# Causal selection of attention weights on GpSimd instead of mask products on TensorE, and one more item in the denominators' products

## The chip, the core and the metric

The kernel runs on one NeuronCore of a Trainium2 chip. A core has TensorE (PE, the matrix engine), VectorE (DVE), ScalarE (ACT), GpSimd (POOL) and the queue that issues transfers (SP); each works through its own list of instructions in order, and they wait for one another on semaphores. The metric is device time in microseconds, from the first to the last instruction of one execution; a lower time is better.

## The reference

The input is x, 2 x 2048 rows of 512. Every row is normalised; then one branch is attention and the other a gated feed-forward net with ternary weights.

```
xn = layernorm(x)
s  = attention(layernorm(xn) * ln_g + ln_b)      # 16 heads of 32, causal, f32
     scores = where(causal, q @ k.T / sqrt(32), -inf);  A = softmax(scores);  s = (A @ v) @ Wo + bo
g  = silu(square(relu(xn @ tern(w_fc).T)) @ tern(w_proj).T)    # hidden 1280
out = x + s * g
```

A query may see only keys at or before its own place: this is what the masks, and in the changed kernel the selects, bring about.

## The kernel before, in words

A first block (`front_block`, about 350 us) normalises the rows and makes queries, keys and values, each float split in a head and a tail of 16 bits. The change touches only the constants that GpSimd sets up at its start (lines 339 to 353).

The second block (`attend_block`) is attention, with the feed-forward net, the output projection and the row maxima of later groups woven in between. A quad is four heads of one batch (8 quads, numbered from 0). A group is a quad with 512 queries, g = 0 to 3 (32 groups; in the last quad they run 3, 2, 1, 0). An item of a group is one key tile of 128 keys: a group has 4g full items (keys 0 to 4g - 1) and then the four key tiles on the diagonal, in three items of 512, 384 and 256 + 128 columns, since queries ahead of a key tile are left out. Keys are counted within the group: g = 3 has keys 0 to 15 in 15 items, of which 12 to 15 are on the diagonal. A quad has 36 items, all quads 288.

The order of the work is written out by hand. Every engine runs a loop over steps n, one item each. At step n:

- TensorE makes the scores of item n + 2 (`scores`, line 1150; keys by queries, in three PSUM banks `st_ps`), two heads at a time, then `weighted(n)` (line 1189), the product of the values with the weights of item n, four heads beside each other in `o_ps`. Between them stand products of row maxima (line 108), of the feed-forward net (lines 1252 and 1268), and in later steps the output projection (line 1237). On the diagonal each score product is followed by a product of 128 columns, `mask_kq` with the unit matrix `identb`, that adds -1e30 above the diagonal (line 1170).
- ScalarE takes the exponential of the scores of item n + 2 into the ring `w32`, which holds six items (line 1329), and does the feed-forward net's relu, square and 16-bit head.
- GpSimd adds item n + 1 to the running sum `acc` (`add`, line 1397, 128 x 2048 elements), if its key is among the summed ones: keys 1 to 4, 1 to 8 and 1 to 10 for g = 1, 2 and 3 (`summed_keys`). It also makes the feed-forward net's remainders `s_tl` (line 1403), multiplies and splits the outputs (lines 1408, 1412), and gates the projected rows of the first 16 output tiles (lines 1417, 1419). From step 268 on, with no maxima left, VectorE does the sums (line 1502).
- VectorE takes the row maxima out of the PSUM ring `mx_ps` (lines 116 and 118), the reciprocals and the last steps of the output.

After the last item of a group TensorE makes the denominators (`denominators`, line 1207): a product of ones with `acc` (line 1217) and one with each item that is not in `acc` (line 1221). GpSimd's first sum of the next group waits for these. ScalarE may write an item over the one six steps before it only when its product and its sum are done.

Of the kernel before, what the change touches and what calls it, by code (L numbers as in the profile page):

```python
# [22 lines left out]
F32 = mybir.dt.float32  # L23
F16 = mybir.dt.float16
# [4 lines left out]
P = 128  # L29
# [8 lines left out]
G = 512  # L38
# [152 lines left out]
def front_block(nc, x, ins, qk_dram, v_dram, xf_dram, kept):  # L191
# [5 lines left out]
    with ExitStack() as ctx:  # L197
# [61 lines left out]
        with nc.Block() as block:  # L259
# [78 lines left out]
            def _(pool):  # L338
                nc.gpsimd.memset(kept["ident32"][:], 0.0).then_inc(s_zero, 1)
                nc.gpsimd.memset(ones[:], 1.0).then_inc(s_zero, 1)  # L340
                for t in (kept["ident16"], kept["identb"], kept["mask_kq"], kept["mask_qk"], minus16):
                    nc.gpsimd.memset(t[:], 0.0).then_inc(s_zero, 1)
                nc.gpsimd.memset(kept["half"][:], -0.5).then_inc(s_zero, 1)
                pool.wait_ge(s_zero, 8)
                for t in (kept["ident32"], kept["ident16"], kept["identb"]):
                    nc.gpsimd.affine_select(out=t[:], in_=t[:], compare_op=ALU.not_equal, fill=1.0, base=0,
                                            pattern=[[-1, P]], channel_multiplier=1).then_inc(s_ones, 1)
                nc.gpsimd.affine_select(out=minus16[:], in_=minus16[:], compare_op=ALU.not_equal, fill=-1.0, base=0,
                                        pattern=[[-1, P]], channel_multiplier=1).then_inc(s_ones, 1)
                nc.gpsimd.affine_select(out=kept["mask_kq"][:], in_=kept["mask_kq"][:], compare_op=ALU.is_ge, fill=-BIG,  # L350
                                        base=0, pattern=[[1, P]], channel_multiplier=-1).then_inc(s_ones, 1)
                nc.gpsimd.affine_select(out=kept["mask_qk"][:, G - P:G], in_=kept["mask_qk"][:, G - P:G], compare_op=ALU.is_ge, fill=-BIG,
# [330 lines left out]
            def _(pe):  # L683
# [91 lines left out]

                pe.wait_ge(s_ones, 6)
                pe.wait_ge(ld_vec, 80)
# [137 lines left out]
def summed_keys(g):  # L915

    return JT * g + (0, 1, 1, -1)[g]

# [13 lines left out]
ADDED = sums_after()  # L932
QUIET = step_of_round(NR - 1) + 1

def attend_block(nc, x, qk_dram, v_dram, xf_dram, gate_dram, o_dram, out, kept):
# [3 lines left out]
    with ExitStack() as ctx:  # L940
# [54 lines left out]
        s_av, s_oc = sem("s_av"), sem("s_oc")  # L995
        s_add = sem("s_add")
        s_turn, s_taken = sem("s_turn"), sem("s_taken")
# [8 lines left out]
        with nc.Block() as block:  # L1006
# [135 lines left out]
            def _(pe):  # L1142
# [7 lines left out]
                def scores(n, half):  # L1150

                    u = n // NI
                    k, g, parts, _ = ITEMS[n]
                    if half == 0 and n in GROUP_START:
                        if k >= FIRST_QUERIES:
                            pe.wait_ge(ld_q[k % Q_RING], query_loads(k))
                        if k >= 2:
                            pe.wait_ge(ld_m[k % Q_RING], row_stores(k))
                        if n % NI == 0 and u:
                            pe.wait_ge(ld_k[u % 2], key_loads(u))  # L1160
                    for h in (2 * half, 2 * half + 1):
                        if HQ * n + h >= 3:
                            pe.wait_ge(s_exp, HQ * n + h - 2)
                        for key, q0, at in parts:
                            to = st_ps[:, (HQ * n + h) % 3, at:at + G - q0]
                            diagonal = key >= JT * g
                            last = nc.tensor.matmul(to, kb[0:98, u % 2, h, key * P:(key + 1) * P], qc[0:98, k % Q_RING, h, q0:G],  # L1167
                                                    start=True, stop=not diagonal)
                            if diagonal:
                                last = nc.tensor.matmul(to[:, 0:P], kept["identb"][:], kept["mask_kq"][:], start=False, stop=True)  # L1170
                        last.then_inc(s_st, 1)
# [17 lines left out]
                def weighted(n):  # L1189
# [7 lines left out]
                    if n in GROUP_START:  # L1197
                        pe.wait_ge(s_oc, k)
                    pe.wait_ge(s_exp, HQ * n + HQ)
                    for key, q0, at in parts:  # L1200
                        for h in range(HQ):
# [182 lines left out]
            def _(pool):  # L1384
                nc.gpsimd.memset(ones[:], 1.0).then_inc(s_set, 1)

                def add(n):
                    k, g, parts, _ = ITEMS[n]
                    pool.wait_ge(s_exp, HQ * n + HQ)
                    if parts[0][0] == 1:  # L1390
                        if k:
# [28 lines left out]

                for n in range(-1, N + TAIL):
                    if n + 1 < N:
                        _, g, parts, _ = ITEMS[n + 1]
                        if 0 < parts[0][0] < summed_keys(g) and n + 1 < QUIET:
                            add(n + 1)
# [10 lines left out]
            def _(dve):  # L1436
# [56 lines left out]
                def add(n):  # L1493
                    k, g, parts, _ = ITEMS[n]
                    dve.wait_ge(s_exp, HQ * n + HQ)
                    if parts[0][0] == 1:
                        dve.wait_ge(s_turn, TURN["sums", k - 1] + 1)
# [50 lines left out]
def build(nc, X, ln_g, ln_b, Wq, bq, Wk, bk, Wv, bv, Wo, bo, w_fc, w_proj, out):  # L1548

    with ExitStack() as ctx:  # L1550
        def sb(name, shape, dt):
            return ctx.enter_context(nc.sbuf_tensor(name, shape, dt))
        kept = dict(
            ident32=sb("ident32", [P, P], F32), ident16=sb("ident16", [P, P], F16), identb=sb("identb", [P, P], BF16),
            mask_kq=sb("mask_kq", [P, P], BF16), mask_qk=sb("mask_qk", [P, G], BF16),
            half=sb("half", [P, JT], F32), ones_dh=sb("ones_dh", [P, DH], F32),
# [40 lines left out]
```

## Time and profile before

| what | us |
|---|---|
| three timed runs, median (lowest to highest) | 1643.23 (1642.2 to 1646.56) |
| the profiled execution, device time | 1643.05 |
| its span | 1641.3 |
| TensorE busy | 1584.3 (97%) |
| VectorE busy | 1165.6 (71%) |
| GpSimd busy | 1055.8 (64%) |
| ScalarE busy | 937.4 (57%) |
| mask products (line 1170), shown busy | 97.5 |
| GpSimd's sums (line 1397), busy | 743.8 |

Busy shares are an average over stages. The chain is the work that ended last, followed back from the end of the span: each piece is what released the next one.
### The profile page before, as it was taken

To read this page: it belongs to the slowest core of one execution; us is meant where nothing else is said; L and a number is where in the kernel's file an instruction comes from. 1 tells how busy PE (TensorE), PEld (TensorE's weight loads), DVE (VectorE), ACT (ScalarE), POOL (GpSimd) and SP (SyncE) were. 2 spreads that over 40 slices of the span, in tenths; PEclk is the share of its full clock that TensorE was granted. 3 is DMA by queue.
4 is the path that set the end of the run, shared out by engine and by line. 5 is a ranking of instruction groups with operands and counts; after the bars stand their busy time and mean duration, and the time that the engine had idled before them with its cause. 6 is when DMAs were issued, how large, how long until landed. Compare 5 with 4: busy or idle time off the path is not lost.

```text
span 1641.3 us, 28715 instructions
## 1 busy us (share of the span) xinstructions
PE 1584.3 (97%) x10753; PEld 730.1 (44%) x10753; DVE 1165.6 (71%) x2499; ACT 937.4 (57%) x1941; POOL 1055.8 (64%) x551
## 2 busy tenths in 40 slices
PE   6899998999999999999999999999999999998998
PEld 3455554444444443444444444444444444443433
DVE  6674535558877877877787777767776877675657
ACT  4355332336675776768576766655675657565640
POOL 2223334106994999599589949895989599885200
PEclk9899999989999999999999999999999999999999
DMA  5555453460003111211311032123213322211225
GB/s 200 173 154 195 132 171 109 128 177 25 27 24 104 36 31 49 69 43 37 102 34 35 20 98 94 63 66 115 81 43 94 88 81 69 77 40 65 84 84 180
DMA packets 118307, 143.44 MB, mean 87 GB/s; under 512 B 8580, under 2 KB 84376, under 8 KB 118168
## 3 DMA queue, kind: packets, MB, share of 16 engines
q1 hardware_dynamic: 118168, 141.60, 27.7%
q8 instruction: 86, 1.41, 0.4%
q14 instruction: 53, 0.43, 0.1%
HBM read 83.63 MB, written 57.67 MB: 86 GB/s over the span
## 4 chain that ended last, share of the span: by engine, by line
PE 59%; POOL 14%; DVE 3%; issue 2%; ACT 0%; DMA 0%; SPq 0%; POOLq 0%; DVEq 0%; ACTq 0%
PE o_ps L1203 13%; POOL acc L1397 12%; PE mx_ps L108 11%; PE st_ps L1167 11%; PE ff_ps L1268 7%; PE ff_ps L1252 6%; PE mx_ps L1221 4%; PE mx_ps L1237 4%; PE st_ps L1170 2%; PE mx_ps L1217 1%; DVE mx L118 1%; DVE den L1471 1%; POOL o L1408 1%; POOL s_tl L1403 0%; DVE acc L1502 0%
## 5 line engine op out<-in xcount | busy, mean ns | idle before, releaser
L1329 ACT ACTIVATE w<-st_ps 128x512 f32<-128x512 f32 (+1 forms) x1152 | 596.1, 572 | 380.6 <-PE st_ps L1167 209.6
L1397 POOL TENSOR_TENSOR acc<-acc,w 128x2048 f32<-128x2048 f32 x142 | 644.1, 4536 | 5.7
L118 DVE TENSOR_REDUCE mx<-mx_ps 128x1 f32<-128x512 f32 x752 | 502.7, 685 | 128.4 <-PE mx_ps L108 120.4
L108 PE MATMUL mx_ps<-kb,qc 96*128 96x512 f16 (+2 forms) x1232 | 422.4, 352 | 3.1 <-PEq L259 1.6
L1167 PE MATMUL st_ps<-qc,kb 98*128 98x512 f16 (+3 forms) x1280 | 355.7, 351 | 8.3 <-ACT w L1329 8.1
L1203 PE MATMUL o_ps<-w,vq 128*32 128x512 f32 (+3 forms) x2560 | 294.9, 542 | 0.0
L116 DVE CUSTOM_DVE_ANT_0 mx_ps<-mx_ps,mask_qk 128x128 f32<-128x128 f32 x480 | 235.7, 495 | 56.3 <-PE mx_ps L108 53.6
L1403 POOL TENSOR_TENSOR s_tl<-q,s_hd 128x256 f16<-128x256 f32 x160 | 112.8, 708 | 222.9 <-ACT s_hd L1358 222.8
L108 PEld LDWEIGHTS mx_ps<-kb,qc 96*128 96x128 f16 x1232 | 117.6, 97 | 212.7 <-DVE mx L118 68.3
L1167 PEld LDWEIGHTS st_ps<-qc,kb 98*128 98x128 f16 x1280 | 118.6, 99 | 163.1 <-ACT w L1329 90.9
L1252 PE MATMUL ff_ps<-xf,fc_T 128*128 128x256 f16 x1280 | 189.0, 272 | 0.0
L1252 PEld LDWEIGHTS ff_ps<-xf,fc_T 128*128 128x128 f16 x1280 | 123.0, 97 | 54.0 <-issue 0.2
L391 POOL TENSOR_SCALAR qk_head<-qk 128x512 f16<-128x512 f32 x64 | 45.6, 717 | 127.0 <-ACT qk L454 113.8
L1268 PE MATMUL ff_ps<-proj_T,s_hd 128*128 128x512 f16 x320 | 122.4, 383 | 5.0 <-POOL s_tl L1403 4.9
L1268 PE MATMUL ff_ps<-proj_T,s_tl 128*128 128x512 f16 x320 | 122.1, 382 | 0.0
L1397 POOL TENSOR_TENSOR acc<-w 128x2048 f32<-128x2048 f32 x22 | 99.7, 4530 | 31.9 <-PE mx_ps L1221 31.9
L1471 DVE RECIPROCAL den<-den 128x128 f32<-128x128 f32 x128 | 118.5, 937 | 0.0
L454 ACT ACTIVATE qk<-pjs,qk_bias,unscale 128x512 f32<-128x512 f32 x64 | 49.6, 776 | 113.4 <-PE pjs L773 108.4
L559 DVE TENSOR_TENSOR qk_tail<-qk,qk_head 128x512 f16<-128x512 f32 x64 | 46.9, 737 | 79.8 <-POOL qk_head L391 79.7
L1203 PEld LDWEIGHTS o_ps<-w,vq 128*32 128x32 f32 x2560 | 53.8, 108 | 103.0 <-issue 83.8
L1170 PE MATMUL st_ps<-mask_kq,identb 128*128 128x128 bf16 x512 | 97.5, 222 | 0.0
L1349 ACT ACTIVATE r<-ff_ps 128x256 f32<-128x256 f32 x160 | 61.3, 383 | 55.9 <-PE ff_ps L1252 55.8
(159 smaller groups left out, 1835.9 us busy)
## 6 DMA issues: line engine op xcount, KB each, us to landing
xin<-in_L_attn_X SPq DMA_DIRECT2D x8, 1024.0 KB, 7.7
qk_split<-qk_head SPq DMA_DIRECT2D x64, 128.0 KB
qk_split<-qk_tail SPq DMA_DIRECT2D x64, 128.0 KB
v_split<-v SPq DMA_DIRECT2D x32, 256.0 KB, 4.5
qc<-qk_split SPq DMA_DIRECT2D x32, 256.0 KB, 3.9
vq<-v_split SPq DMA_DIRECT2D x16, 512.0 KB, 5.2
xf<-xf_split SPq DMA_DIRECT2D x16, 512.0 KB, 4.1
gate<-g SPq DMA_DIRECT2D x32, 256.0 KB, 2.2
```

The lines of the kernel that those rows point to most:

```text
L108: return nc.tensor.matmul(bank[:, 0:w], q[0:96, h, i * P:(i + 1) * P], k[0:96, h, 0:w], start=True, stop=True)
L116: return nc.vector.tensor_tensor_reduce(bank[:, 0:w], bank[:, 0:w], kept["mask_qk"][:, G - w:G], 1.0, -BIG, ALU.add, ALU.max, mx[:, k % 2, ...
L118: return nc.vector.tensor_reduce(mx[:, k % 2, c, JT * h + i:JT * h + i + 1], bank[:, 0:w], AX.X, ALU.max)
L1167: last = nc.tensor.matmul(to, kb[0:98, u % 2, h, key * P:(key + 1) * P], qc[0:98, k % Q_RING, h, q0:G], start=True, stop=not diagonal)
L1170: last = nc.tensor.matmul(to[:, 0:P], kept["identb"][:], kept["mask_kq"][:], start=False, stop=True)
L1203: last = nc.tensor.matmul(o_ps[d, q0:G], vq[:, key, d], w32[:, n % W_RING, h, at:at + G - q0], start=(key == 0), stop=(key == JT * g + JT ...
L1252: last = nc.tensor.matmul(ff_ps[:, 0:FT], kept["fc_T"][:, k, m * P:(m + 1) * P], xf[:, t, k], start=(k == 0 and t == 0), stop=(k == KT - 1 ...
L1268: last = nc.tensor.matmul(ff_ps[:], w[:, m, t * P:(t + 1) * P], kept["proj_T"][:, m], start=(m == 0 and w is s_hd), stop=(m == HT - 1 and ...
L1329: nc.scalar.activation(w32[:, n % W_RING, h, 0:cols], st_ps[:, (HQ * n + h) % 3, 0:cols], ACT.Exp, scale=SCALE).then_inc(s_exp, 1)
L1397: nc.gpsimd.tensor_tensor(acc[:], first[:], w32[:, n % W_RING], ALU.add).then_inc(s_add, 1)
L1403: nc.gpsimd.tensor_tensor(s_tl[:, m], q32[:, m % 2], s_hd[:, m], ALU.subtract).then_inc(s_sl, 1)
L1471: nc.vector.reciprocal(den[:, k % 2, c], den[:, k % 2, c]).then_inc(s_rec, 1)
```

## The change

Four things change. TensorE's mask product is gone, and with it the two constants that it read. In its place GpSimd runs an `affine_select` on the exponentials of each diagonal key tile, in place in `w32`, over four heads of 128 queries, that writes zero where the key lies after the query (`causal`, 128 instructions). TensorE's `weighted` waits for that select (`s_causal`) in diagonal items. `summed_keys` goes from (0, 1, 1, -1) to (0, 0, 0, -1) above 4g: keys 1 to 3, 1 to 7 and 1 to 10 are summed in `acc`, and the 512-column diagonal item of g = 1 and g = 2 becomes part of the denominators' products. `CAUSAL_AT` puts the select of item n at GpSimd's step n - 2, or n - 3 for key 12 of g = 3, ahead of that step's sum.

```diff
@@ front_block, gpsimd @@
-                for t in (kept["ident16"], kept["identb"], kept["mask_kq"], kept["mask_qk"], minus16):
+                for t in (kept["ident16"], kept["mask_qk"], minus16):
...
-                nc.gpsimd.affine_select(out=kept["mask_kq"][:], in_=kept["mask_kq"][:], compare_op=ALU.is_ge, fill=-BIG,
-                                        base=0, pattern=[[1, P]], channel_multiplier=-1).then_inc(s_ones, 1)
...
 def summed_keys(g):
-    return JT * g + (0, 1, 1, -1)[g]
+    return JT * g + (0, 0, 0, -1)[g]
...
+def masked_tiles():
+    done, count = {}, 0
+    for n in range(N):
+        _, g, parts, _ = ITEMS[n]
+        count += sum(key >= JT * g for key, _, _ in parts)
+        done[n] = count
+    return done
+
+MASKED = masked_tiles()
+CAUSAL_AT = {n - (3 if ITEMS[n][1] == NG - 1 and ITEMS[n][2][0][0] == JT * (NG - 1) else 2): n for n in range(N) if ITEMS[n][2][0][0] >= JT * ITEMS[n][1]}
...
@@ tensor, scores @@
-                            diagonal = key >= JT * g
                             last = nc.tensor.matmul(to, kb[0:98, u % 2, h, key * P:(key + 1) * P], qc[0:98, k % Q_RING, h, q0:G],
-                                                    start=True, stop=not diagonal)
-                            if diagonal:
-                                last = nc.tensor.matmul(to[:, 0:P], kept["identb"][:], kept["mask_kq"][:], start=False, stop=True)
+                                                    start=True, stop=True)
...
@@ tensor, weighted @@
                     pe.wait_ge(s_exp, HQ * n + HQ)
+                    if parts[0][0] >= JT * g:
+                        pe.wait_ge(s_causal, MASKED[n])
...
@@ gpsimd @@
+                def causal(n):
+                    _, g, parts, _ = ITEMS[n]
+                    pool.wait_ge(s_exp, HQ * n + HQ)
+                    for key, q0, at in parts:
+                        tile_ = w32[:, n % W_RING, :, at:at + P]
+                        nc.gpsimd.affine_select(out=tile_, in_=tile_, compare_op=ALU.is_ge, fill=0.0, base=0,
+                                                pattern=[[0, HQ], [1, P]], channel_multiplier=-1).then_inc(s_causal, 1)
...
-                for n in range(-1, N + TAIL):
-                    if n + 1 < N:
+                for n in range(-2, N + TAIL):
+                    if n in CAUSAL_AT:
+                        causal(CAUSAL_AT[n])
+                    if 0 <= n + 1 < N:
                         _, g, parts, _ = ITEMS[n + 1]
                         if 0 < parts[0][0] < summed_keys(g) and n + 1 < QUIET:
                             add(n + 1)
```

GpSimd's queue in a group with g = 2, before (`acc` is the running sum, `w` the ring of weights; s_exp comes from the exponentials):

```order
L1397 TENSOR_TENSOR acc<-w 128x2048 [waits s_turn,s_exp]
L1412 TENSOR_TENSOR o_hl<-o,o_hl 128x512 [waits s_oh]
L1397 TENSOR_TENSOR acc<-acc,w 128x2048 [waits s_add,s_exp] x4
L1408 TENSOR_TENSOR o<-o,den 128x512 [waits s_oc,s_rec]
L1397 TENSOR_TENSOR acc<-acc,w 128x2048 [waits s_add,s_exp] x3
L1412 TENSOR_TENSOR o_hl<-o,o_hl 128x512 [waits s_oh]
L1403 TENSOR_TENSOR s_tl<-q,s_hd 128x256 [waits s_f2,s_sh]
```

And the same place after the change:

```order
L1430 TENSOR_TENSOR o<-o,den 128x512 [waits s_oc,s_rec]
L1419 TENSOR_TENSOR acc<-acc,w 128x2048 [waits s_add,s_exp]
L1404 AFFINE_SELECT w<-w 128x4x128 [waits s_exp]
L1419 TENSOR_TENSOR acc<-acc,w 128x2048 [waits s_add,s_exp]
L1404 AFFINE_SELECT w<-w 128x4x128 [waits s_exp]
L1434 TENSOR_TENSOR o_hl<-o,o_hl 128x512 [waits s_oh]
L1404 AFFINE_SELECT w<-w 128x4x128 [waits s_exp]
L1404 AFFINE_SELECT w<-w 128x4x128
L1425 TENSOR_TENSOR s_tl<-q,s_hd 128x256 [waits s_f2,s_sh]
```

The eighth sum is gone; the first select stands between the sixth and the seventh, the other three behind the seventh.

GpSimd's queue at the end of a group with g = 3, before, from the eighth sum to the first remainder of the next block:

```order
L1397 TENSOR_TENSOR acc<-acc,w 128x2048 [waits s_add,s_exp]
L1412 TENSOR_TENSOR o_hl<-o,o_hl 128x512 [waits s_oh]
L1397 TENSOR_TENSOR acc<-acc,w 128x2048 [waits s_add,s_exp] x2
L1403 TENSOR_TENSOR s_tl<-q,s_hd 128x256 [waits s_f2,s_sh]
```

And after:

```order
L1419 TENSOR_TENSOR acc<-acc,w 128x2048 [waits s_add,s_exp]
L1434 TENSOR_TENSOR o_hl<-o,o_hl 128x512 [waits s_oh]
L1419 TENSOR_TENSOR acc<-acc,w 128x2048 [waits s_add,s_exp]
L1404 AFFINE_SELECT w<-w 128x4x128 [waits s_exp]
L1419 TENSOR_TENSOR acc<-acc,w 128x2048 [waits s_add,s_exp]
L1404 AFFINE_SELECT w<-w 128x4x128 [waits s_exp] x2
L1404 AFFINE_SELECT w<-w 128x4x128
L1404 AFFINE_SELECT w<-w 128x4x128 [waits s_exp] x3
L1404 AFFINE_SELECT w<-w 128x4x128
L1425 TENSOR_TENSOR s_tl<-q,s_hd 128x256 [waits s_f2,s_sh]
```

The select of key 12 stands between the ninth and the tenth sum, those of keys 13, 14 and 15 behind the tenth, and then the four of the next quad's g = 0.

TensorE's queue at the end of a group with g = 2, before: the value products of the last item and the denominators.

```order
L1203 MATMUL o_ps<-w,vq 32x256 [waits s_exp]
L1203 MATMUL o_ps<-w,vq 32x256 x3
L1203 MATMUL o_ps<-w,vq 32x128 x4
L1217 MATMUL mx_ps<-acc,ones_dh 32x512 [waits s_taken,s_add]
L1217 MATMUL mx_ps<-acc,ones_dh 32x512 x3
L1221 MATMUL mx_ps<-w,ones_dh 32x384 x4
L1221 MATMUL mx_ps<-w,ones_dh 32x256 x4
L1221 MATMUL mx_ps<-w,ones_dh 32x128 x4
```

And after:

```order
L1214 MATMUL o_ps<-w,vq 32x256 [waits s_causal,s_exp]
L1214 MATMUL o_ps<-w,vq 32x256 x3
L1214 MATMUL o_ps<-w,vq 32x128 x4
L1228 MATMUL mx_ps<-acc,ones_dh 32x512 [waits s_taken,s_add]
L1228 MATMUL mx_ps<-acc,ones_dh 32x512 x3
L1232 MATMUL mx_ps<-w,ones_dh 32x512 x4
L1232 MATMUL mx_ps<-w,ones_dh 32x384 x4
L1232 MATMUL mx_ps<-w,ones_dh 32x256 x4
L1232 MATMUL mx_ps<-w,ones_dh 32x128 x4
```

The value product has a second wait, and the denominators have four products of 512 columns more.

## Rows read from the trace of the kernel before

**Rows 1.** The page: busy us (share) x instructions; shares of the chain by engine.

```profile
PE 1584.3 (97%) x10753; PEld 730.1 (44%) x10753; DVE 1165.6 (71%) x2499; ACT 937.4 (57%) x1941; POOL 1055.8 (64%) x551
...
PE 59%; POOL 14%; DVE 3%; issue 2%; ACT 0%; DMA 0%; SPq 0%; POOLq 0%; DVEq 0%; ACTq 0%
```

**Rows 2.** The waits: who for whom, us in total, times, longest.

```profile
ACT w L1329 <- PE st_ps L1170: 147.4, 108, 4.7
...
PE tps L711 <- DMA kb<-in_L_attn_Wq: 6.5, 1, 6.5
...
PE ff_ps L1268 <- POOL s_tl L1403: 4.9, 6, 1.0
```

**Rows 3.** Groups by line: count, busy us, mean ns of one, idle before.

```profile
L1397 POOL TENSOR_TENSOR acc<-acc,w 128x2048 f32<-128x2048 f32 x142 | 644.1, 4536 | 5.7
...
L1170 PE MATMUL st_ps<-mask_kq,identb 128*128 128x128 bf16 x512 | 97.5, 222 | 0.0
```

**Rows 4.** Timeline of TensorE at a diagonal item: start us, us, what.

```profile
501.48 0.22 PE L1170 MATMUL st_ps<-mask_kq,identb 128*128 128x128 bf16 x1
501.53 0.22 PE L1167 MATMUL st_ps<-qc,kb 98*128 98x128 f16 x1
501.59 0.22 PE L1170 MATMUL st_ps<-mask_kq,identb 128*128 128x128 bf16 x1
501.65 0.27 PE L108 MATMUL mx_ps<-kb,qc 96*128 96x256 f16 x1
```

**Rows 5.** The chain in order of time: start us, us, what.

```profile
380.98 1.14 DVE mx L118 x2
...
556.75 1.30 PE mx_ps L1221 x24
...
675.91 2.15 PE mx_ps L1221 x32
```

**Rows 6.** Groups by line on GpSimd: other one-input instructions.

```profile
L367 POOL TENSOR_SCALAR xn<-xn,r 128x512 f32<-128x512 f32 x32 | 21.6, 692 | 0.8
...
L342 POOL MEMSET mask_qk<- 128x512 bf16 x1 | 0.5, 528 | 0.0
L346 POOL TENSOR_SCALAR_AFFINE_SELECT identb<-identb 128x128 bf16<-128x128 bf16 x1 | 0.3, 293 | 0.0
...
L342 POOL MEMSET identb<- 128x128 bf16 x1 | 0.2, 204 | 0.0
```

**Rows 7.** Timeline of GpSimd: late sums in g = 2 and g = 3.

```profile
583.55 13.88 POOL L1397 TENSOR_TENSOR acc<-acc,w 128x2048 f32<-128x2048 f32 x3
...
645.16 9.21 POOL L1397 TENSOR_TENSOR acc<-acc,w 128x2048 f32<-128x2048 f32 x2
...
1099.99 9.19 POOL L1397 TENSOR_TENSOR acc<-acc,w 128x2048 f32<-128x2048 f32 x2
...
1260.36 9.20 POOL L1397 TENSOR_TENSOR acc<-acc,w 128x2048 f32<-128x2048 f32 x2
```

**Rows 8.** Timeline of TensorE: value products on the diagonal, quads 1, 4, 5.

```profile
595.87 0.85 PE L1203 MATMUL o_ps<-w,vq 128*32 128x384 f32 x8
...
652.65 1.06 PE L1203 MATMUL o_ps<-w,vq 128*32 128x512 f32 x8
657.68 0.85 PE L1203 MATMUL o_ps<-w,vq 128*32 128x384 f32 x8
660.06 0.86 PE L1203 MATMUL o_ps<-w,vq 128*32 128x256 f32 x16
...
1104.88 1.07 PE L1203 MATMUL o_ps<-w,vq 128*32 128x512 f32 x8
1109.91 0.85 PE L1203 MATMUL o_ps<-w,vq 128*32 128x384 f32 x8
...
1265.24 1.06 PE L1203 MATMUL o_ps<-w,vq 128*32 128x512 f32 x8
```

More of the change, by code:

```diff
@@ L340, in _ @@
                 nc.gpsimd.memset(ones[:], 1.0).then_inc(s_zero, 1)
-                for t in (kept["ident16"], kept["identb"], kept["mask_kq"], kept["mask_qk"], minus16):
+                for t in (kept["ident16"], kept["mask_qk"], minus16):
                     nc.gpsimd.memset(t[:], 0.0).then_inc(s_zero, 1)
                 nc.gpsimd.memset(kept["half"][:], -0.5).then_inc(s_zero, 1)
-                pool.wait_ge(s_zero, 8)
-                for t in (kept["ident32"], kept["ident16"], kept["identb"]):
+                pool.wait_ge(s_zero, 6)
+                for t in (kept["ident32"], kept["ident16"]):
                     nc.gpsimd.affine_select(out=t[:], in_=t[:], compare_op=ALU.not_equal, fill=1.0, base=0,
@@ L774, in item @@
                     last.then_inc(s_pj, 1)
-                pe.wait_ge(s_ones, 6)
+                pe.wait_ge(s_ones, 4)
                 pe.wait_ge(ld_vec, 80)
@@ L995, in attend_block @@
         s_av, s_oc = sem("s_av"), sem("s_oc")
-        s_add = sem("s_add")
+        s_add, s_causal = sem("s_add"), sem("s_causal")
         s_turn, s_taken = sem("s_turn"), sem("s_taken")
@@ L1389, in add @@
                     pool.wait_ge(s_exp, HQ * n + HQ)
+                    if parts[0][0] >= JT * g:
+                        pool.wait_ge(s_causal, MASKED[n])
                     if parts[0][0] == 1:
@@ L1495, in add @@
                     dve.wait_ge(s_exp, HQ * n + HQ)
+                    if parts[0][0] >= JT * g:
+                        dve.wait_ge(s_causal, MASKED[n])
                     if parts[0][0] == 1:
@@ L1553, in build @@
         kept = dict(
-            ident32=sb("ident32", [P, P], F32), ident16=sb("ident16", [P, P], F16), identb=sb("identb", [P, P], BF16),
-            mask_kq=sb("mask_kq", [P, P], BF16), mask_qk=sb("mask_qk", [P, G], BF16),
+            ident32=sb("ident32", [P, P], F32), ident16=sb("ident16", [P, P], F16),
+            mask_qk=sb("mask_qk", [P, G], BF16),
             half=sb("half", [P, JT], F32), ones_dh=sb("ones_dh", [P, DH], F32),
```

## The prediction, made before the changed kernel ran

> **What bounds the kernel now.** I read the page's busy shares and chain first, then the waits, then the timelines of TensorE and GpSimd in the stretches that the change touches. In [rows 1] TensorE (PE) is busy 97% of the span and stands for 59% of the chain that ended last; GpSimd (POOL) is next with 14%. The waits say who sets the pace: ScalarE waits 147.4 us in all for the products that end with the mask, while TensorE waits only 4.9 us, six times, for GpSimd's split remainders [rows 2]. So where the diagonal items run, TensorE is what the others wait for, and its time is the measure. The second thing to look at is how far behind GpSimd is when an item on the diagonal comes up, since the change makes TensorE wait for GpSimd exactly there. GpSimd takes 4536 ns for the sum of one item, 128x2048 elements [rows 3], TensorE through an item in about 4 us, so GpSimd falls behind during the long groups (g = 2 and g = 3) and has caught up only at their end.
>
> **The profiled execution** took 1643.05 us around its span of 1641.3 us; the median of the three timed runs is 1643.23 us, so the sum below can be laid on either (0.2 us apart). A measurement of this kernel can tell about 0.3% (4.9 us) from no change.
>
> **1. The mask products go.** There are 512, each shown with 222 ns [rows 3], 97.5 us busy. That figure holds the way through the array, which lies under the next product; what a product costs a full TensorE is the distance to the next start. In [rows 4] the masks at 501.48 and 501.59 are followed 0.05 and 0.06 us later, and a score product of the same 128 columns takes the same 0.06: 0.055 us each. 512 x 0.055 = 28.2 us off TensorE. Their weight loads lie beside other products and give nothing.
> The Trainium skill ("TensorE: Matmul & The Clock Gate", Back-to-back issue gap) states about 81 ns for each load-and-multiply pair of 128 columns in a sustained stream. By that the masks would be worth 41.5 us instead of 28.2 and the result 13 us lower, near 1621. The rows do not agree: pairs stand 0.05 to 0.06 us apart here, and the sum goes by them.
>
> **2. One more item in the sums.** In the 16 groups with g = 1 or 2 the diagonal's 512-column item is no longer added on GpSimd but multiplied by ones on TensorE. The piece with 24 instructions takes 1.30 us in the chain, the one with 32 (it has the 512-column item as well) 2.15 us [rows 5]: 0.85 us each, 16 x 0.85 = +13.6 us. The adds that go are 14 on GpSimd and two on VectorE (the last quad's, which lie beside TensorE). TensorE alone: -28.2 + 13.6 = -14.6 us.
>
> **3. The selects on GpSimd.** 128 are added, four a group, each over 4 x 128 elements in place. The trace has them only 128 wide, 293 ns [rows 6]. Bounds for 512 elements: the one-input instruction of 128x512 (692 ns) from below, four times 293 (1172 ns) from above. Between them: the memsets of 128 and 512 columns (204 and 528 ns) differ by 324 for 384 elements, so about 97 ns are fixed; the select's 293 less 97 leave 196 for 128 elements, and 97 + 4 x 196 = 881. I take 0.87 us. GpSimd loses 14 x 4.54 = 64 us and gains 128 x 0.87 = 111: 48 us more on an engine busy 1056 us. That sum alone costs nothing; what counts is the place.
>
> **4. The new wait.** TensorE's product of weights and values of a diagonal item now waits for that item's select, and the select stands in GpSimd's queue behind older sums. Behind the waiting product on TensorE's queue are the scores of later items, and ScalarE's exponentials wait for those. I follow GpSimd's queue from the sums around it (one sum after another: 4.63 us) and compare with the start of the product, less the masks no longer ahead of it.
> g = 2, 558 to 602 us: the sixth sum ends at 583.55 + 4.63 = 588.2; select of key 8 to 589.05, seventh sum to 593.7, select of key 9 to 594.55. The product of key 9 started at 595.87 [rows 8], 16 masks earlier is 594.97: 0.4 us to spare.
> g = 3, 602 to 664 us: the ninth sum runs 645.16 to 649.77 [rows 7]; select of key 12 to 650.6, tenth sum to 655.25, select of key 13 to 656.1, of 14 and 15 to 657.9. The products started at 652.65, 657.68 and 660.06 [rows 8]; with 16, 20 and 24 masks gone that is 651.8, 656.6 and 658.7. No wait, but only 0.5 to 1.1 us left. Quads 0 to 3 repeat this stretch to a hundredth.
> Quad 4, the same place, with two projections' products on GpSimd as well: ninth sum from 1099.99, to 1104.6, select to 1105.5; the product of key 12 started at 1104.88, now 1104.0: 1.5 us of wait. Key 13: select to 1110.9 against 1109.91 - 1.1 + 1.5: 0.6 more. Quad 5: from 1260.36, select to 1265.8 against 1265.24 - 0.9: 1.5 us. In quad 6 a projection on TensorE stands right ahead of the product of key 12 and none on GpSimd ahead of the select, so I count no wait. In the last quad's g = 3 the GpSimd chain sets the pace and one select comes ahead of the last remainder that TensorE needs: +0.9. Sum of waits: 2.1 + 1.5 + 0.9 = 4.5 us.
>
> **5. What can't be collected.** In the first quad, from 375 to 396 us, the chain is VectorE's maxima [rows 5]: TensorE's saving of 16 masks there (0.9, say 1 us) brings nothing. Setting up fewer constants at the start is covered by the loads that the first projections wait for (6.5 us in [rows 2]); without that cover it would be worth under 1 us.
>
> Sum: -28.2 + 13.6 + 4.5 + 1.0 = -9.1 us, 1643.2 - 9.1 = **1634 us**.
>
> With the select at 0.69 us the waits are 3.8 us (1633.5). At 1.17 us quads 0 to 3 wait 0.4 in g = 3 and 0.2 in g = 2 each, quad 4 2.9, quad 5 1.8, the last 1.2: 8.3 us, 1638. With no wait at all and the full saving: 1628.6.
>
> **Rivals.**
> (a) The queue has more slack than I count (the sums start earlier because TensorE reaches them earlier, and a late item is caught up): 1628.6, or below if the masks cost TensorE more than 0.055, down to 1621. For it: in most places the select is ready. Against: twice the ninth sum ends after TensorE wants the next item.
> (b) The select over four separate stretches of 128 is dearer than four of them: slower. The place is the end of g = 3 in every quad, where a select and four behind it precede TensorE's products. At 1.5 us the waits are 1.5 (g = 2) and 1.7 (g = 3) in quads 0 to 3, 5 in quad 4, 2.5 in quad 5, 1.5 in the last: 22 us, and 1643.2 - 14.6 + 1 + 22 = 1652. The point from which it decides is about 1.3 us a select. For it: no row has this shape. Against: the instructions in [rows 6] grow with their elements and have small fixed parts. The Trainium skill ("GPSIMD Engine Reference", Elementwise — side-by-side cycle accounting) warns that data-dependent branching costs GpSimd about 12 cycles an element, some 5 us a select by its clock of 1.2 GHz, and every group would then wait. The 293 ns of 128 elements speak against that.
> (c) The saving is lost in other waits, the added sums are not: TensorE's 0.055 us gaps fill with waits for exponentials or for VectorE's banks. With half of the saving, 1643.2 - 14.1 + 13.6 + 5.5 = 1648; with three quarters, 1641. Against: [rows 2], ScalarE waits for TensorE at these very products.
>
> **Chances.** The forecast (1630.5 to 1638.3) 0.46; (a) 0.17; (b) 0.15, nearly all of it slower; (c) 0.22, most of it within 0.3%, the rest slower. Faster by over 0.3% (below 1638.3): 0.63; within: 0.19; slower: 0.18. The range from 1627 to 1645 leaves out the cheap end of (a) and most of (b).
>
> **What the profile after would show.** TensorE's instructions fewer by 512 less 128 (two each for the 64 added products); the sums' piece 2.15 us in 24 of the 32 groups; the select's line 128 times at 0.8 to 0.95 us; in the waits, TensorE's value products behind the select's line with 3 to 6 us in all, at the ends of g = 3 in quads 4 and 5. A select over 1.2 us, or waits for it in every group, would make the forecast wrong; so would a growing wait of TensorE's score products for ScalarE.

## The result, and the profile after

The changed kernel takes **1632.61 us**, median of four runs (1630.64 to 1635.1), against 1643.74 (1642.2 to 1646.56) for the kernel before in the same rounds. The ratio is 0.9937, with a 95% interval from 0.9924 to 0.995: 11.1 us or 0.6% faster. The forecast was 1634. The profiled execution took 1630.64 us around a span of 1628.9. The ratios leave out executions more than 1.5% above the fastest of their kernel; one kernel below, with all of VectorE's gating, had two such among its six.

The page after, busy us (share) x instructions, and shares of the chain that ended last; it answers [rows 1]:

```profile
PE 1568.5 (96%) x10369; PEld 699.9 (43%) x10369; DVE 1154.8 (71%) x2497; ACT 933.7 (57%) x1941; POOL 1069.0 (66%) x661
...
PE 56%; POOL 15%; DVE 4%; issue 2%; ACT 0%; DMA 0%; SPq 0%; POOLq 0%; DVEq 0%; ACTq 0%
...
L1404 POOL TENSOR_SCALAR_AFFINE_SELECT w<-w 128x512 f32<-128x512 f32 x128 | 81.5, 652 | 103.7 <-ACT w L1340 103.7
```

TensorE is shorter by 15.8 us and by 384 instructions (512 masks less 128 products for the sums), and is still the bound. GpSimd gained 13.2 us of work, not the 48 that step 3 worked out, mostly because a select takes 652 ns in the mean.

The denominators' piece in the chain (start us, us, what) answers [rows 5]; it has 32 instructions, 2.15 or 2.20 us, in 24 of the 32 groups:

```profile
554.30 2.15 PE mx_ps L1232 x32
```

The waits after (who for whom: us in total, times, longest), which answer [rows 2]:

```profile
ACT w L1340 <- PE st_ps L1178: 367.4, 294, 5.3
...
PE st_ps L1178 <- ACT w L1340: 7.4, 5, 4.1
...
PE ff_ps L1279 <- POOL s_tl L1425: 5.5, 7, 1.0
...
PE o_ps L1214 <- POOL w L1404: 1.2, 1, 1.2
```

ScalarE still waits for TensorE, and TensorE for ScalarE's exponentials hardly: the saving was not handed back to that pair. The wait put down to the select is one of 1.2 us. What the selects cost is more than this line shows, as a run without them tells below: in quad 5 the wait for a select stands under ScalarE's name.

Quad 1, end of g = 3, answers [rows 7] and [rows 8]. GpSimd's timeline (start us, us, what):

```profile
643.66 4.54 POOL L1419 TENSOR_TENSOR acc<-acc,w 128x2048 f32<-128x2048 f32 x1
648.14 0.65 POOL L1404 TENSOR_SCALAR_AFFINE_SELECT w<-w 128x512 f32<-128x512 f32 x1
648.74 4.53 POOL L1419 TENSOR_TENSOR acc<-acc,w 128x2048 f32<-128x2048 f32 x1
653.21 1.82 POOL L1404 TENSOR_SCALAR_AFFINE_SELECT w<-w 128x512 f32<-128x512 f32 x3
```

TensorE's value products there, with no idle time ahead of them:

```profile
650.22 1.06 PE L1214 MATMUL o_ps<-w,vq 128*32 128x512 f32 x8
...
655.01 0.85 PE L1214 MATMUL o_ps<-w,vq 128*32 128x384 f32 x8
...
657.15 0.86 PE L1214 MATMUL o_ps<-w,vq 128*32 128x256 f32 x16
```

The select of key 12 is done at 648.8, its product starts at 650.22: 1.4 us to spare (forecast: 1.2). For key 13 it is 653.8 against 655.01. This is the tightest place of quads 0 to 3, and nothing waits.

Quad 4, the same place: GpSimd's timeline, then TensorE's, the product of key 12 with its wait in brackets.

```profile
1092.74 4.51 POOL L1419 TENSOR_TENSOR acc<-acc,w 128x2048 f32<-128x2048 f32 x1
1097.21 0.62 POOL L1404 TENSOR_SCALAR_AFFINE_SELECT w<-w 128x512 f32<-128x512 f32 x1
1097.82 4.52 POOL L1419 TENSOR_TENSOR acc<-acc,w 128x2048 f32<-128x2048 f32 x1
```

```profile
1097.98 1.06 PE L1214 MATMUL o_ps<-w,vq 128*32 128x512 f32 x8 [1.20 <-POOL w L1404]
```

The sum ends at 1097.2, the select at 1097.8, the product starts 0.15 us later, after 1.20 us of nothing. Here the queue is late, as forecast.

**By stage.** A stage runs from the end of one group's denominators on TensorE to the end of the next group's. The numbers are differences of such lengths, after less before. They sum to -12.2 us, of 12.4 between the two profiled executions.

| stage | after less before, us |
|---|---|
| quads 1 to 3, each: g = 0, 1, 2, 3 | -0.48, -0.10, +0.08, -1.40 |
| quad 0: start to g = 0, then 1, 2, 3 | -0.26, +0.57, +0.09, -1.41 |
| quads 4, 5, 6: g = 3 (their other groups as in quads 1 to 3) | +0.25, -0.91, -0.85 |
| last quad: g = 3, 2, 1, 0 | -0.16, -0.32, -1.46, -0.49 |

A quad of the pattern gives 1.90 us, eight of them 15.2. What is missing to that stands in quad 4 (1.65), quad 5 (0.5), quad 6 (0.55), the last quad's g = 3 (1.24) and quad 0's g = 1 (0.67); the last quad's g = 2 and g = 1 bring 0.40 and 1.36 more than the pattern.

Part of this is only how the masks fall into the stages. TensorE makes scores two items ahead, so a stage with g = 3 also holds the first eight mask products of the next quad's g = 0. Here are the mask products of the kernel before (window, length, busy us and count, then the granted clock, DMA share, GB/s) in g = 3 of quad 3 and of quad 6:

```profile
898.99:961.45 62.46, 4.75 (x24) 1.00 0.14 38
1374.64:1442.15 67.51, 3.00 (x16) 1.00 0.20 64
```

Behind quad 6 comes a g = 3, which starts with full items: 16 masks and not 24. Eight fewer, at 0.057 us each as measured below, are 0.46 of the 0.55 us that quad 6 lacks. The last quad's g = 3 holds 16 too, and its g = 1 holds 24 where the others hold 16.

### The profile page after: what moved, and what is told of

The parts are those of the page before. It is cut to its first block, busy times and chain, and to the rows that moved or that the text cites. A ratio compares the mean times of both kernels' runs of the same rounds, so it can differ in the third digit from the quotient of the medians.

```text
span 1628.9 us, 28125 instructions
## 1 busy us (share of the span) xinstructions
PE 1568.5 (96%) x10369; PEld 699.9 (43%) x10369; DVE 1154.8 (71%) x2497; ACT 933.7 (57%) x1941; POOL 1069.0 (66%) x661
## 3 DMA queue, kind: packets, MB, share of 16 engines
q8 instruction: 83, 1.36, 0.3%
## 4 chain that ended last, share of the span: by engine, by line
PE 56%; POOL 15%; DVE 4%; issue 2%; ACT 0%; DMA 0%; SPq 0%; POOLq 0%; DVEq 0%; ACTq 0%
POOL acc L1419 14%; PE o_ps L1214 12%; PE mx_ps L108 11%; PE st_ps L1178 11%; PE ff_ps L1279 7%; PE ff_ps L1263 6%; PE mx_ps L1232 5%; PE mx_ps L1248 3%; PE mx_ps L1228 1%; DVE mx L118 1%; DVE den L1495 1%; POOL o L1430 1%; DVE acc L1528 1%; DVE mx_ps L116 1%; POOL s_tl L1425 0%
## 5 line engine op out<-in xcount | busy, mean ns | idle before, releaser
L1419 POOL TENSOR_TENSOR acc<-acc,w 128x2048 f32<-128x2048 f32 x128 | 580.3, 4533 | 2.7
L1178 PE MATMUL st_ps<-qc,kb 98*128 98x512 f16 (+3 forms) x1280 | 336.3, 351 | 7.6 <-ACT w L1340 7.4
L1178 PEld LDWEIGHTS st_ps<-qc,kb 98*128 98x128 f16 x1280 | 112.1, 98 | 163.6 <-ACT w L1340 96.6
L1404 POOL TENSOR_SCALAR_AFFINE_SELECT w<-w 128x512 f32<-128x512 f32 x128 | 81.5, 652 | 103.7 <-ACT w L1340 103.7
```

What stands on the lines that cost most here:

```text
L1404: nc.gpsimd.affine_select(out=tile_, in_=tile_, compare_op=ALU.is_ge, fill=0.0, base=0, pattern=[[0, HQ], [1, P]], channel_multiplier=-1). ...
L1419: nc.gpsimd.tensor_tensor(acc[:], first[:], w32[:, n % W_RING], ALU.add).then_inc(s_add, 1)
```

## The experiments

My theory, as in the prediction: TensorE's own time per product and per sum carries the result, and the select costs only where GpSimd's queue is behind, at a few ends of g = 3. Rivals: the gain is that of other waits, or of the first block; the select costs in every group; the sums' move is free or even the source of the gain. First the terms by themselves.

**The changed kernel again**, nothing edited.

> The changed kernel again, beside the others on one chip. Both theories: 1631 to 1635 us, about 11 us under the kernel before.

1634.69 us (1632.32 to 1635.15), ratio 0.9944 [0.9932, 0.9957]. The result repeats. In its profile the front block ends 2.7 us later than in the first one, and the last quad's g = 1 takes 38.55 us against 37.25. Two executions of the same program (columns: window, length, busy us with instructions of PE, PEld, DVE, ACT, POOL, then the granted clock, DMA share, GB/s), the first execution, then this one:

```profile
1562.00:1587.00 25.00, 22.77 (x155) 8.62 (x156) 8.62 (x12) 11.05 (x23) 4.53 (x6) 0.93 0.22 74
```

```profile
1565.00:1590.00 25.00, 22.86 (x137) 8.30 (x141) 8.35 (x10) 11.05 (x23) 4.53 (x6) 0.86 0.19 64
```

The granted clock is 0.93 in one and 0.86 in the other. So the -1.46 us of that stage is not the change's as it stands. The stage before it, the last quad's g = 2, takes 48.01 us in the first execution, 48.26 in this one and 47.4 in six edited versions of the changed kernel, the one that does every select twice among them. The front block and these two stages are therefore left out where terms are compared below. The 28 stages from quad 0's g = 1 to the last quad's g = 3 repeat within 0.02 us each, and after less before is -9.7 us in them in both executions.

**No selects** (the changed kernel; weights aren't made causal, the exponentials' argument is divided by 16).

```diff
-                    if parts[0][0] >= JT * g:
-                        pe.wait_ge(s_causal, MASKED[n])
...
-                    if n in CAUSAL_AT:
-                        causal(CAUSAL_AT[n])
```

> The changed kernel without its selects and without TensorE's wait for them (it leaves out the causal masking of the weights, and scales the exponential's argument down by 16 so that all values stay finite). Queue theory: TensorE loses 3.4 us in the changed kernel by late selects in quads 4 to 7, which come back: about 1629 us, 3 to 4 us under the control, and the g = 3 stretch of quad 4 falls by some 1.6 us. Rival (what falls short of the full saving has another cause than the selects' queue): the same as the control within 1 us.

1629.75 us (1628.54 to 1629.95), 0.9916 [0.9903, 0.993]: 4.9 us under the control's median, 2.9 under the first result's. By stage, against after: quad 4 g = 3 -1.56, quad 5 g = 3 -0.73, last quad g = 3 -0.60, all the rest of the 28 within 0.02. The selects cost **2.9 us** there, all of it at the places named, more than twice what the line of waits shows. The last quad's g = 2 is 0.58 shorter as well, but it is just as short with every select done twice, so that isn't theirs. Quad 6 doesn't change.

**The masks alone** (the kernel before without mask products, the same part left out, the argument divided as above).

```diff
-                                                    start=True, stop=not diagonal)
-                            if diagonal:
-                                last = nc.tensor.matmul(to[:, 0:P], kept["identb"][:], kept["mask_kq"][:], start=False, stop=True)
+                                                    start=True, stop=True)
```

> The kernel before without the mask products and with nothing in their place (it leaves out the causal masking of the weights, exponential's argument scaled down by 16). Theory that TensorE is the bound at the masks' places, 0.055 us each: 512 of them are worth 28 us, less about 1 us in the first quad where VectorE sets the pace, so about 1616 to 1617 us. Rival (their time fills with waits for exponentials and for VectorE's banks): half of it or less, 1630 us or more.

1616.59 us (1612.33 to 1617.23), 0.9827 [0.9812, 0.9842]: -26.7 us. By stage -0.48, -0.96, -0.78, -1.41 in each of quads 1 to 3, that is 3.63 us for 64 products: 0.057 us each, where step 1 had 0.055. Quad 6's g = 3 brings 0.84 here too. By the 81 ns a pair that the Trainium skill states ("TensorE: Matmul & The Clock Gate", Back-to-back issue gap) it would have been some 41 us, as an estimate; this case shows 0.057 a product.

**The sums alone** (the kernel before with one item less in `acc`).

```diff
-    return JT * g + (0, 1, 1, -1)[g]
+    return JT * g + (0, 0, 0, -1)[g]
```

> The kernel before, masks kept, with only the diagonal's 512-column item of g = 1 and 2 moved from GpSimd's sum to TensorE's products. Theory: 16 x 0.85 = 13.6 us more, less about 1 us that a less late GpSimd gives back in the quads with gating: 1656 to 1657 us. Rival (TensorE has holes that take them, or GpSimd's shorter queue pays for them): 1644 to 1650 us.

1654.82 us (1652.67 to 1656.15), 1.0067 [1.0055, 1.008]: +11.6 us between the medians, +11.7 between the profiled spans; +0.86 in each g = 1 and g = 2 of quads 0 to 6, and -0.25 in quad 5's g = 3. Step 2 had 0.85 a group. What the last quad pays (+0.17 and -0.34) stands in the two stages that vary, and can't be read. In the 28 stages the masks alone bring -24.4 us, the sums alone +11.8, and the selects +2.9: together -9.7, as much as the change measures there. No other cause of the gain is needed. The timed medians are coarser: -26.7 + 11.6 = -15.1, where the run without selects, which is both halves in one kernel, has -13.5. The rival that the moved sums are free falls.

**The select twice, and three times** (each of the 128 repeated in place).

```diff
+                        for c in range(2):
+                            if c:
+                                pool.wait_ge(s_causal, done + c)
...
```

The second has `range(3)`.

> The changed kernel with every select issued twice in place, so a select costs GpSimd some 1.25 us in place of 0.63. Queue theory, by the late items of each stretch: quads 0 to 3 now wait 0.6 us in g = 2 and 0.6 in g = 3, quads 4 to 7 some 3.6 us more together: 8 us over the changed kernel, about 1641 to 1643 us. Rival (GpSimd's work off the path costs nothing, waits come from elsewhere): 1633 to 1635.

> Every select three times, some 1.87 us. Queue theory: from about 1.1 us on each further 0.1 us costs in every quad, four places in a row: 3.0 us in g = 2 and 3.1 in g = 3 of quads 0 to 3, about 11 more in quads 4 to 7: 36 us over the changed kernel, 1665 to 1672, the step from two to three much larger than from one to two. A rival with a cost in proportion to GpSimd's added time (81 us more for each repeat) would give equal steps.

Twice: 1639.87 us (1638.23 to 1642.0), 0.9985 [0.9972, 0.9998]. Three times: 1686.13 (1680.34 to 1689.59), 1.0259 [1.0236, 1.0282]. The waits of value products for the select, in the first and in the second:

```profile
PE o_ps L1214 <- POOL w L1408: 4.8, 5, 1.9
```

```profile
PE o_ps L1214 <- POOL w L1408: 45.1, 29, 2.6
```

The first repetition costs 5.2 us over the control's median and 8.5 in the 28 stages, the next one 46 and 45: a queue, not a price per instruction. The first lands at the ends of g = 3 (+0.84 in each of quads 0 to 3) and of g = 2 (+0.47 in quads 1 to 3), and at the places that were late before. The second I had sized some 14 to 21 us too small: against the changed kernel, g = 2 and g = 3 of quads 1 to 3 pay 3.3 to 5.3 us each, and their g = 1, which I had left out, 1.26. This says where rival (b) would have begun: with 1.27 us in the place of each select the kernel takes as long as the one before within 0.15%, with 1.9 us it is 2.6% slower. The prediction's "about 1.3 us" was the right point.

**The select by head** (four of 128 x 128 in place of one of 4 x 128).

```diff
-                        tile_ = w32[:, n % W_RING, :, at:at + P]
+                        for h in range(HQ):
+                            tile_ = w32[:, n % W_RING, h, at:at + P]
```

> Every select cut into four, one of 128x128 for each head. If a 128-wide select costs what the one in the first block does (0.245 us from start to start), a key tile costs 0.98 us in place of 0.63, which the queue theory has just inside the slack of quads 0 to 3: 2 us over the changed kernel, 1635 to 1636. If the price of a select is linear in its elements without a fixed part, nothing changes.

1635.65 us (1632.78 to 1635.93), 0.9951 [0.9933, 0.9969]. Its group line (count, busy us, mean ns, idle before):

```profile
L1405 POOL TENSOR_SCALAR_AFFINE_SELECT w<-w 128x128 f32<-128x128 f32 x512 | 131.4, 299 | 85.9 <-ACT w L1340 85.9
```

The 128-wide select costs 299 ns in the mean and 292 in the median, near the 293 of [rows 6]; the 512-wide one 652 and 634. By the medians (634 - 292) / 384 = 0.89 ns an element, and some 178 ns are fixed. Step 3 took the fixed part from memsets, 97 ns, and that was its error: the select's fixed part is larger, and the growth per element smaller. In the 28 stages only quad 4 (+0.81), quad 5 (+0.38) and the last quad (+0.39) pay for it.

**The added sums given back to GpSimd** (the changed kernel with the old `summed_keys`).

```diff
-    return JT * g + (0, 0, 0, -1)[g]
+    return JT * g + (0, 1, 1, -1)[g]
```

> The changed kernel with only the diagonal sums of g = 1 and 2 moved back to GpSimd. Prices alone: TensorE has 13.6 us less, so 1620 us. Queue theory: in g = 2 the eighth sum (4.6 us) then stands ahead of the last item's selects, which end 2.7 us after TensorE wants them in quads 0 to 4, while g = 1 gains 0.85: about +1.0 us in each of those quads, -1.7 in the others, in all 1633 to 1635, no gain over the changed kernel.

1638.71 us (1632.86 to 1643.05), 0.9972 [0.9957, 0.9987]: 4 us above the control's median, not equal, though its twelve executions lie 10 us apart. GpSimd's timeline in quad 2, end of g = 2, and TensorE's product behind it:

```profile
742.07 4.56 POOL L1419 TENSOR_TENSOR acc<-acc,w 128x2048 f32<-128x2048 f32 x1
746.57 1.17 POOL L1434 TENSOR_TENSOR o_hl<-o,o_hl 128x512 f16<-128x512 f32 x1
747.67 1.24 POOL L1404 TENSOR_SCALAR_AFFINE_SELECT w<-w 128x512 f32<-128x512 f32 x2
```

```profile
749.06 0.86 PE L1214 MATMUL o_ps<-w,vq 128*32 128x256 f32 x16 [2.41 <-POOL w L1404]
```

One sum and the output's split stand ahead of two selects. TensorE does 0.86 us less, and waits 2.41. g = 2 costs some 1.6 us more in quads 1, 3 and 4 (3.31 here) and quad 6's g = 1 3.46, while g = 1 of quads 1 to 4 gains 0.18; quads 0 and 5 end up 0.4 and 0.7 us shorter. So the added cost of step 2 isn't a loss that could have been left out: it buys GpSimd the room for the selects.

**Something better.** The losses are at three places, where GpSimd's queue holds gating (`gated`, two instructions of 1.3 us) or a split ahead of a select. Two ways to empty it. First, VectorE gates all tiles.

```diff
-LATE = 16
+LATE = 0
```

> The changed kernel with the gating of the first 16 output tiles on VectorE too, as the later 16 have it (GpSimd loses 32 instructions of 1.27 us, VectorE gains 32 of 0.70). Queue theory: the waits of quads 4, 5 and 6 (1.65, 0.5, 0.55 us) go, and in the last quad's g = 3, which GpSimd's chain sets, 2.6 us and the wait of the last remainder: about 5 us under the changed kernel, 1628 to 1629. Rival (VectorE, 71% busy, holds up TensorE's banks in exchange): 1633 or more.

1701.63 us (1683.68 to 1719.33), 1.0324 [1.0281, 1.0367]. Without the two longest of its six executions the median is 1694.9, some 66 us over what I expected. VectorE's timeline at one of these tiles:

```profile
1083.04 16.67 DVE L1513 TENSOR_TENSOR y<-y,gt 128x512 f32<-128x512 f32 x1
1099.74 0.69 DVE L1515 TENSOR_TENSOR y<-y,xt 128x512 f32<-128x512 f32 x1
```

GpSimd at the same time:

```profile
1078.89 4.55 POOL L1419 TENSOR_TENSOR acc<-acc,w 128x2048 f32<-128x2048 f32 x1
1083.37 0.69 POOL L1425 TENSOR_TENSOR s_tl<-q,s_hd 128x256 f16<-128x256 f32 x1
1084.00 4.52 POOL L1419 TENSOR_TENSOR acc<-acc,w 128x2048 f32<-128x2048 f32 x1
...
1094.65 4.51 POOL L1419 TENSOR_TENSOR acc<-acc,w 128x2048 f32<-128x2048 f32 x1
```

And who pays, in the waits:

```profile
PE mx_ps L108 <- DVE mx L118: 55.8, 13, 16.1
```

The instruction takes 0.69 us wherever GpSimd is idle beside it, and here 16.67 us, beside a row of GpSimd's instructions; it ends when that row has ended, at 1099.7 (the last sum: 1094.65 + 4.51 = 1099.2). Another took 11.60 us and ended in the same way. One of 4.87 us was held by a single sum. VectorE's reductions stand behind it, the PSUM banks of the maxima stay full, and TensorE waits 55.8 us for them. In quad 4's g = 3, which takes 88.8 us where it took 70.1 after, TensorE's granted clock is 0.90 and not 1.00. The profiled execution (span 1717.6 us) is the longest of the six, so the size is read from the timed runs; the mechanism stands in the next kernel's profile too. The Trainium skill ("SBUF — State Buffer", Who interferes with whom) says that an instruction of VectorE with two inputs in SBUF and one of GpSimd that reads SBUF exclude one another, and that the later one is held until the first has finished. The exclusion agrees with the trace, and so does the length of 4.87 us, beside one sum. The 16.67 us don't agree: there it was held not by one sum of 4.5 us but by the whole row.

Second, the remainder of the tenth hidden tile ahead of that step's sum, so that TensorE's feed-forward product doesn't wait for it (the last row of [rows 2]).

```diff
+                        if n % SPAN == HT - 1 and n >= 0:
+                            square_tail(n // SPAN, n % SPAN)
                         if 0 < parts[0][0] < summed_keys(g) and n + 1 < QUIET:
                             add(n + 1)
-                    if 0 <= n < N and n % SPAN < HT:
+                    if 0 <= n < N and n % SPAN < HT - 1:
```

> The changed kernel with GpSimd's remainder of the tenth hidden tile placed ahead of that step's sum instead of behind it. Theory: in g = 3 of quads 0 to 3 TensorE waits 1.0 us for that remainder, which lies 4.5 us earlier then; the select of key 12 has 1.4 us to spare and takes up the rest: 1.0 us in each of four quads, less in the others: 4 us under the changed kernel, 1629 to 1630. Rival (GpSimd's chain as such sets g = 3, so the wait moves to the selects): 1633 to 1634.

1629.40 us (1628.82 to 1630.01), 0.9924 [0.9908, 0.994]; the interval overlaps that of the changed kernel, so the gain is read by stage, 2.8 us in the 28. 0.80 us less in g = 3 of quads 0 to 3, 0.58 in quad 6, 0.65 in the last. In quad 4 it costs 1.57, which I had not expected: the scores come earlier there, GpSimd does not, and the wait for key 12's select grows:

```profile
1094.64 1.30 PE L1214 MATMUL o_ps<-w,vq 128*32 128x512 f32 x8 [2.19 <-POOL w L1404]
```

**Both of these edits together.**

> Both edits. Theory: they add up, and with GpSimd less late the second brings its 1.0 us in quads 4 to 6 too: 10 to 12 us under the changed kernel, 1621 to 1624.

1689.75 us (1685.91 to 1706.29), 1.0312 [1.0275, 1.035]: the same miss. Its profiled execution, 1687.43 us, shows the same multiplications and additions at up to 7.19 us in place of 0.69, with this wait of TensorE:

```profile
PE mx_ps L108 <- DVE mx L118: 29.2, 12, 6.8
```

**The remainder first, and four tiles gated later**, on GpSimd as before, four to seven steps later; their stores and the next loads move with them.

```diff
+GATE_LATER = {2: 4, 7: 5, 12: 6, 14: 7}
...
+                    for i in tiles_due(n, 1):
+                        if i < LATE:
+                            gated(i)
```

> The kernel with the tenth hidden tile's remainder first (tail_first), and the gating of four output tiles (the third, eighth, thirteenth and fifteenth, at steps 171, 206, 241 and 255) moved 4 to 7 steps later on GpSimd, behind the selects of that group, with their stores and the next loads moved too. GpSimd keeps the gating, so no instruction of VectorE reads two SBUF operands beside its sums. Queue theory: quad 4's g = 3, where late selects cost 3.2 us in tail_first, gets about 3 us back, quads 5 and 6 some 1.5 together, and in the last quad's g = 3 the chain of GpSimd is 2.6 us shorter: 6 to 7 us under tail_first, 1622 to 1624 us. Rival (what moves later collides with the next group's selects or holds the transfer queue): 1629 or more.

**1623.85 us** (1622.25 to 1624.37), 0.989 [0.9866, 0.9913], against 1640.83 for the kernel before in the same rounds. Both intervals lie apart from the changed kernel's 0.9937 [0.9924, 0.995]. Quad 4's GpSimd, to be held against the window shown of after:

```profile
1089.63 4.53 POOL L1426 TENSOR_TENSOR acc<-acc,w 128x2048 f32<-128x2048 f32 x1
1094.12 0.63 POOL L1411 TENSOR_SCALAR_AFFINE_SELECT w<-w 128x512 f32<-128x512 f32 x1
...
1099.19 0.64 POOL L1411 TENSOR_SCALAR_AFFINE_SELECT w<-w 128x512 f32<-128x512 f32 x1
1099.80 1.28 POOL L1446 TENSOR_TENSOR y<-y,gt 128x512 f32<-128x512 f32 x1
```

The gating now stands behind the selects of keys 12 and 13, and key 12's select is done 3.1 us earlier, 2.3 of them within this stage. Against the version with the remainder first, quad 4's g = 3 is 3.87 us shorter, quad 5's 0.73, the last quad's 2.35. The whole stage g = 3 of quad 4, in after and in this version (same columns as above):

```profile
1042.69:1112.78 70.09, 67.97 (x441) 27.98 (x442) 47.71 (x107) 40.26 (x85) 62.76 (x31) 1.00 0.20 59
```

```profile
1041.92:1109.71 67.79, 67.70 (x441) 28.00 (x442) 47.73 (x107) 40.28 (x85) 62.89 (x31) 1.00 0.19 58
```

The same 441 products: TensorE idles 2.1 us in the first (70.09 - 67.97) and 0.1 in the second, and the other engines do the same work in both. What the selects and the remainders had cost here is gone.

## Why the prediction came out as it did, by its steps

- **Step 1, masks: right.** 0.055 us forecast for each, 0.057 measured by stage. With the first quad's part that can't be collected, 27.2 us forecast; alone they brought 26.7 between the medians. Reading the distance to the next start, not the 222 ns shown, made it.
- **Step 2, sums: right for one, 2 us too much in all.** 0.86 us a group measured against 0.85, in the 14 groups of quads 0 to 6; 11.6 in all against 13.6. Quad 5 gives 0.25 back. What the last quad's two groups pay stays open, since their stages vary by as much between executions of one kernel.
- **Step 3, the select: missed.** 0.87 us forecast, bounds 0.69 to 1.17, measured 0.634 (median), outside the bounds; "the select's line 128 times at 0.8 to 0.95 us" did not come. The term that failed is the fixed part: 97 ns taken from memsets, a different instruction, where the select has about 178. The 692 ns of another operation, taken as a floor, were none. The sum ahead of a select was sized too long as well: 4.63 us taken from [rows 7], and 4.48 from its start to the select's (643.66 to 648.14).
- **Step 4, the waits: the quads right, the sizes off.** 4.5 us forecast, 2.9 by the run without selects. Quad 4 2.1 against 1.56. Quad 5 1.5 against 0.73: there the select was 0.24 us shorter, and GpSimd 0.6 us earlier. That is seen from the start of the sum ahead of the select to the product of key 12. Before, 1265.24 - 1260.36 = 4.88 us ([rows 7, 8]), or 4.0 less the masks; after, 4.6 without its wait of 0.67. The next lines are GpSimd's timeline there, after, and then TensorE's:

```profile
1252.08 4.52 POOL L1419 TENSOR_TENSOR acc<-acc,w 128x2048 f32<-128x2048 f32 x1
1256.57 0.62 POOL L1404 TENSOR_SCALAR_AFFINE_SELECT w<-w 128x512 f32<-128x512 f32 x1
```

```profile
1257.34 1.06 PE L1214 MATMUL o_ps<-w,vq 128*32 128x512 f32 x8 [0.67 <-ACT w L1340]
```

  The select ends at 1257.19 and the product starts right behind it, yet the wait of 0.67 us stands under ScalarE's name; only the run without selects shows whose it is. This is why "3 to 6 us in the waits behind the select's line" missed (1.2, once). The cost itself, 2.9, lies just under that span. In the last quad's g = 3 0.60 against 0.9. The slack was sized too small in g = 2 as well: key 9 of quad 1 had 0.4 us to spare by the forecast and has 1.3, by GpSimd's and TensorE's timelines of after:

```profile
591.53 0.64 POOL L1404 TENSOR_SCALAR_AFFINE_SELECT w<-w 128x512 f32<-128x512 f32 x1
```

```profile
593.50 0.85 PE L1214 MATMUL o_ps<-w,vq 128*32 128x384 f32 x8
```

- **Step 5, the first quad: right.** 0.67 us lost against 1.0, at the maxima of the first g = 1.
- **By stage, not a loss:** quad 6's g = 3 brought 0.85 instead of 1.40. It is the same without selects and with the masks alone gone, and follows from its 16 masks in place of 24. The last quad's g = 1 gave 1.46, and next time 0.16.
- **The sum.** -27.2 + 13.6 + 4.5 = -9.1 forecast; -26.7 + 11.6 + 2.9 = -12.2 by the separate runs; -11.1 and -8.6 measured in the two timings of the kernel. Two terms were too dear and both erred the same way; the timing alone couldn't have shown it. That the forecast lies within 2 us of both timings owes something to luck: the two timings differ by as much as these errors.
- **The rivals.** (a) more slack: its mechanism is there, in the 0.6 us of quad 5 and in g = 2, where it saves no wait; its time, 1628.6, would need no waits at all, and that kernel took 1629.75. (b) a dear select: false by the select's line, and its point of decision was borne out by the doubling. (c) the saving lost in other waits: false, since the masks alone brought 26.7.

## What to carry over

Read what an instruction costs a full engine from the distance between starts, then ask only one thing of work that is moved to another engine: how far behind its queue is at the moment the mover will wait. The same four selects cost 2.9 us in three of the 28 stages that can be compared and nothing in the other 25, and moving a few instructions of 1.3 us from ahead of them gave more than a free select would have. Measure the price of a wait by a run without it: the line that names it showed less than half. Before a stage's difference is put down to an edit, look how far that stage moves between two executions of one kernel. Fixed part and slope of an operation's price belong to that operation: two sizes of the same one, measured, or wide bounds.

## What the runs showed of the hardware

- **VectorE held by GpSimd's row of instructions.** An addition or multiplication with both inputs in SBUF, 0.69 us alone, took 4.87, 11.60 and 16.67 us beside instructions of GpSimd. In that profile none of the 32 on the first 16 tiles took 0.70 us or less with GpSimd at work beside it, and none took longer without. The longest, 16.67, 14.83 and 11.60 us, ended about 0.5 us after the end of a whole row of GpSimd's instructions; others got through after one sum, and what lets them through is open. With 16 tiles gated so the kernel is 3.2% slower than the one before. The reverse is mild here: a select that takes 0.63 us elsewhere took 1.40 beside one of VectorE's sums, and ended 0.5 us after it (GpSimd's timeline, then VectorE's):

```profile
1565.37 1.40 POOL L1404 TENSOR_SCALAR_AFFINE_SELECT w<-w 128x512 f32<-128x512 f32 x1 [6.26 <-ACT w L1340]
```

```profile
1563.99 2.28 DVE L1528 TENSOR_TENSOR acc<-acc,w 128x2048 f32<-128x2048 f32 x1
```

- **The select's price** (medians) is 292 ns for 128 elements a partition and 634 for 512, although the 512 lie in four separate stretches.
- **One stage, two lengths.** The last quad's g = 1 takes 37.25 or 38.55 us in two executions of one program, with a granted clock of 0.93 and 0.86 in 25 us of it. The g = 2 before it took 48.01 and 48.26. What decides is open.
